# Last stage: the second octet's products in two blocks of four groups, each followed by its rests

**Profile.** How to read it: one execution, slowest core, us unless ns; L and a number is a source line. 1 busy time by engine, 2 the same in 40 slices (tenths; PEclk the granted TensorE clock), 3 DMA queues, 4 the chain that set the end, 5 groups by cost and what they waited for, 6 DMA issues and landing times.

```text
span 2653.4 us, 56690 instructions
## 1 busy us (share of the span) xinstructions
PE 2573.8 (97%) x21632; PEld 2177.3 (82%) x21632; DVE 2068.2 (78%) x3088; ACT 1508.4 (57%) x2558; POOL 840.9 (32%) x698
## 2 busy tenths in 40 slices
PE   8999799997999789999999999999999999999999
PEld 8999699997999668788787787887787887877777
DVE  5555687686556779888888888888988888888886
ACT  4444322213666556666666666666666666666665
POOL 0000354650000143343343343333433433433431
PEclk9999899998999989999999999999999999999999
DMA  6554000001556577777778778778777777787773
GB/s 238 194 193 166 36 1 1 1 1 72 194 200 221 190 209 221 222 210 208 218 210 229 220 210 218 215 206 235 222 203 222 209 210 220 206 219 209 208 215 104
DMA packets 279162, 476.60 MB, mean 180 GB/s; under 512 B 31496, under 2 KB 261896, under 8 KB 278792
## 3 DMA queue, kind: packets, MB, share of 16 engines
q1 hardware_dynamic: 264584, 447.65, 56.4%
q10 hardware_dynamic: 14336, 25.72, 4.2%
HBM read 319.09 MB, written 102.78 MB: 159 GB/s over the span
## 4 chain that ended last, share of the span: by engine, by line
PE 61%; DVE 1%; DMA 1%; SPq 1%; ACT 1%; issue 1%; ACTq 0%; POOL 0%; DVEq 0%; POOLq 0%
PE d_bank L1103 38%; PE d_bank L1519 13%; PE d_bank L1436 10%; DMA y<-y_spill 1%; DVE y L1389 0%; SPq L1129 0%; DVE y L1333 0%; ACT y L1282 0%; DVE d_y_res L1357 0%; ACT d_v L1281 0%; SPq L1181 0%; DVE d_stack L1348 0%; ACT y L1299 0%; DMA y<-y 0%; DMA d_blocks<-y 0%
## 5 line engine op out<-in xcount | busy, mean ns | idle before, releaser
L1103 PE MATMUL d_bank<-d_v,d_w_hi 128*128 128x448 f32 (+3 forms) x3808 | 1004.4, 358 | 0.3 <-ACT y L1299 0.2
L1299 ACT ACTIVATE y<-d_bank,par 128x448 f32<-128x448 f32 (+1 forms) x1120 | 593.2, 597 | 552.6 <-PE d_bank L1436 317.7
L1255 POOL CAST d_v<-d_v 64x896 fp32r<-64x896 f32 x448 | 528.5, 1180 | 1007.5 <-ACT y L1282 978.0
L1103 PEld LDWEIGHTS d_bank<-d_v,d_w_hi 128*128 128x128 f32 (+1 forms) x3808 | 663.4, 188 | 74.1 <-issue 42.1
L1103 PE MATMUL d_bank<-d_v,d_w_lo 128*128 128x416 f32 (+3 forms) x1904 | 626.5, 348 | 0.0
L1389 DVE TENSOR_SCALAR y<-d_bank,par 128x448 f32<-128x448 f32 x784 | 503.6, 677 | 129.8 <-PE d_bank L1436 75.4
L1519 PE MATMUL d_bank<-y,d_w_out 128*32 128x224 f32 x7168 | 367.5, 355 | 4.4 <-DVE y L1389 0.7
L1103 PEld LDWEIGHTS d_bank<-d_v,d_w_lo 128*128 128x128 f32 (+1 forms) x1904 | 338.8, 188 | 10.4
L1519 PEld LDWEIGHTS d_bank<-y,d_w_out 128*32 128x32 f32 x7168 | 210.0, 109 | 156.3 <-ACT y L1299 70.7
L1333 DVE SCALAR_TENSOR_TENSOR y<-y,coef 128x448 f32<-128x448 f32 x336 | 287.2, 881 | 16.9 <-DMA y<-y_spill 16.6
L1340 DVE TENSOR_TENSOR d_v<-y,d_v 128x448 fp32r<-128x448 f32 x336 | 201.7, 628 | 50.6 <-ACT y L1282 50.2
(11 more groups left out here) (128 smaller groups left out, 3481.5 us busy)
## 6 DMA issues: line engine op xcount, KB each, us to landing
y<-x_dram SPq DMA_DIRECT2D x84, 672.0 KB, 7.1
y<-y_spill SPq DMA_DIRECT2D x84, 672.0 KB, 9.2
y_spill<-c_y SPq DMA_DIRECT2D x28, 1792.0 KB, 6.3
d_x_res<-xr_dram SPq DMA_DIRECT2D x112, 448.0 KB, 6.4
out_dram<-d_res SPq DMA_DIRECT2D x224, 224.0 KB, 2.8
a_x<-x_dram SPq DMA_DIRECT2D x26, 1792.0 KB, 7.0
d_blocks<-y SPq DMA_DIRECT2D x444, 56.0 KB, 2.8
d_blocks<-y ACTq DMA_DIRECT2D x444, 56.0 KB, 2.8
```

Of the source, the lines that this page charges most:

```text
L1103: return nc.tensor.matmul(place_in(to, rows, cols), w, source, **flags)
L1255: nc.gpsimd.tensor_copy(two_rows_of_tiles(ring[half], WT, 2, r), two_rows_of_tiles(ring[half], tile, 2, r)).then_inc(mix_done, 1)
L1299: nc.scalar.activation(h[:, n % HB, cols], hid(k % OCT)[:, cols], ACT.Relu, bias=pv("hid_b")[:, k:k + 1]).then_inc(h_act, 1)
```

**Old kernel.**

| | before |
|---|---|
| time, median of three (range) | 2657.6 us (2652.8 to 2662.22) |
| the profiled execution: its time, its span | 2655.42 us, 2653.4 us |
| TensorE matmul busy | 2573.8 us (97%) |
| TensorE weight load busy | 2177.3 us (82%) |
| VectorE busy | 2068.2 us (78%) |
| ScalarE busy | 1508.4 us (57%) |
| mean granted TensorE clock | 0.987 |
| ScalarE's evictions (L1299) waiting for the rests (L1436) | 314.1 us in 111 waits |
| VectorE's evictions (L1389) waiting for the rests | 70.8 us in 79 waits |
| weight loads of the output products (L1519) waiting for ScalarE's evictions | 70.0 us in 220 waits |

**Computes.**

```python
perception = _perceive(x)                      # x and its 8 shifted copies: 9 * 1024 channels
per_g = perception.reshape(b, 64, 9 * 16, h, w)
hdn = relu(einsum('bmchw,mdc->bmdhw', per_g, w1) + b1)   # 144 -> 128 for each group
dx = einsum('bmdhw,mcd->bmchw', hdn, w2) + b2            # 128 -> 16
return x + dx.reshape(b, 1024, h, w)
```

**Modification.**

`second_mains` and `second_rests` become one function. For each set of four groups it issues the main products and then at once the rests of that set. In the fourth pass each block begins with the first halves of its two wrapped groups, then has the mains of its two others, a wait for the first halves' end, the second halves, a wait for their end, and the rests. Nothing else changes: ScalarE's and VectorE's programs, their waits and the output products stay as they are.

```diff
-            def second_mains(step):
+            def second_octet(step):
                 wraps = 2 * (step // CHUNKS) + 1 == KT - 1
-                for j in (0, 7, 1, 6) if wraps else ORDER:
-                    wait_evicted(step, j)
-                    main_products(step, 1, j)
-                if wraps:
-                    done = 8 * (step % CHUNKS)
-                    for js in PAIRS_WRAPPED:
+                done = 8 * (step % CHUNKS)
+                for two, js in enumerate(PAIRS_WRAPPED):
+                    if wraps:
                         for j in js:
                             wait_evicted(step, j)
                         half_products(step, js, (lower, upper), True)
-                    for n, js in enumerate(PAIRS_WRAPPED):
-                        pe.wait_ge(half_done, done + 2 * n + 2)
+                    for j in SETS[two]:
+                        if not wraps or j not in js:
+                            wait_evicted(step, j)
+                            main_products(step, 1, j)
+                    if wraps:
+                        pe.wait_ge(half_done, done + 4 * two + 2)
                         half_products(step, js, (upper, lower), False)
+                        pe.wait_ge(half_done, done + 4 * two + 4)
+                    rest_products(step, 1, two)
...
-            def second_rests(step):
-                for two in range(2):
-                    if 2 * (step // CHUNKS) + 1 == KT - 1:
-                        pe.wait_ge(half_done, 8 * (step % CHUNKS) + 6 + 2 * two)
-                    rest_products(step, 1, two)
...
                 first_mains(step)
-                second_mains(step)
-                second_rests(step)
+                second_octet(step)
                 second_phase(step)
```

**Predicted.** TensorE was taken to bound the last stage. Net +0.1 us a step over 112 steps (+11 us), the fourth pass's +14 us and -5 us for hidden switches summed to +20 us: 2677 us, range 2660 to 2694 us.

**After the run.** Change in run time: +2.2%.

The changed kernel takes 2716.9 us (2713.22 to 2720.7, 4 runs) against 2656.97 us for the kernel before in the same comparison. The ratio is 1.0225, with a 95% interval of 1.0206 to 1.0245: slower by some 60 us. The profiled execution took 2720.7 us, its span is 2718.7 us.

What follows compares the result with a forecast made beforehand.

Steps and rivals of the forecast that it cites:

- the main term: Added switches between 128-row mains and 32-row rests on TensorE: about 0.2 us a step before savings, over 112 steps.
- What bounds the stage: Last stage: TensorE bounds it, almost no slice under nine tenths busy; VectorE and ScalarE wait for its rest products.
- the price of a switch: TensorE, main to first rest 0.28 us, last rest to main 0.30 us, against 0.20 us: 0.08 + 0.10 us a pair.
- The same term again, in the fourth pass: Fourth pass, 28 steps: four further switches between 64-row and 128-row products may add 0.1 to 0.2 us in all.
- The waits for the end of the half products: Fourth pass: half products directly before a wait for their own end, twice a step, an estimated 0.2 us each.
- The gain at the output products: Start of output products: no wait for ScalarE's first half eviction, but a switch costs some 0.3 us anyway; 0.1 us won.
- VectorE's and ScalarE's earlier start: Evictions: VectorE's earlier start is slack in most steps; ScalarE's first half is long evicted before the output products, 0.1 us won.
- Extra switches hidden in steps where VectorE is late (-5 us): Steps where VectorE is late anyway: the extra switches are hidden there, -5 us in all.
- The strongest other way: Weight loads hide switches, 0.19 us at output products falls away: 112 steps bring 21 us, 2636 us; faster by over 0.3% 0.12.

**Why the prediction was wrong.**

The prediction was 20 us slower, 2677 us in a range up to 2694 us; the change made it 60 us slower. The direction was right; the price of the main term was half of what it is, and in the fourth pass about a fifth. In what follows mains are products on 128 rows, rests on 32 rows and halves on 64 rows, and a switch is a change between these.

- **What bounds the stage: right.** TensorE's own sequence does. In the first three passes the added intervals alone explain the step: four of 0.30 us in place of 0.20 us, less 0.08 us, is +0.32 us against 0.29 us measured.
- **The step that failed: the price of a switch.** The prediction took 0.08 and 0.10 us, the lengthening of the interval in which TensorE goes over from mains to rests or back. But the interval behind the first product of the new kind is longer too, about 0.3 us in place of 0.2 us, and it was so before the change (1820.27 to 1820.58). The runs give 0.19 us a switch: with two added in each step of three passes and the fourth pass left alone the kernel took 2679.02 us, with four 2710.58 us, beside 2659.3 us for the kernel before. Where in the step they stand made no difference: with two added and the inserted rests moved nine products later it took 2678.91 us. So the first three passes lost 0.29 us a step, not 0.1 us, and 24.6 us instead of about 8 us.
- **The same term again, in the fourth pass.** There the new order has six switches more than the old, since it also goes between 64-row halves and 128-row mains. The prediction gave the four of them that come on top 0.1 to 0.2 us in all, from no line of the trace. With four added in this pass alone, and no product right behind a wait for halves just issued, each of its steps took 0.76 us longer. Six are 1.14 us of the 1.40 us that a step lost.
- **The waits for the end of the half products: of the right size.** The prediction gave two of them 0.2 us each. In the changed kernel's fourth pass the 54 waits took 0.44 us on average, where the same switch took 0.31 us before, so 0.13 us each. Worked out the other way, what is left of the fourth pass after the switches is 1.40 - 1.14 + 0.08 = 0.34 us for two, 0.17 us each; no run had these two waits alone. With three waits for the product just ahead and no added switch a step took 0.86 us longer, but two of those stand between products of one kind, where a wait costs more.
- **The gain at the output products: right.** The interval before them went from 0.39 to 0.31 us, 0.08 us a step, where 0.1 us was foreseen. The waits for ScalarE fell from 70.0 us to 27.6 us, but idle time with nothing waited for rose from 5.5 to 35.5 us in their place: the switch takes that time anyway. VectorE's and ScalarE's earlier start brought little further.
- **Extra switches hidden in steps where VectorE is late (-5 us): hardly seen.** At 0.32 us a step 84 steps would lose 27 us, and they lost 24.6 us, so at most some 2 us were hidden. The output products' waits for VectorE were few to begin with (3.8 us in 8 waits before, 1.1 us in 2 after). It was not tried by itself.
- **The strongest other way, that weight loads hide the switches: wrong.** At a switch the weight loads no longer run one product ahead (the weights of the first rest are loaded from 1820.71 us on, when that rest itself starts), so they hide nothing.

The main cause of the 60 us is the number of switches on TensorE: two more a step in 84 steps and six more in 28, 336 in all, at 0.19 us each, 64 us. Off that goes 0.08 us in each of 112 steps, 9 us. On it go the two waits of 28 steps, 7 us at 0.13 us each. That makes an estimate of 62 us, beside 59.9 us between the medians and 62.4 us in the profiled stage from step 0's to step 111's output products.

The Trainium skill, "TensorEngine Tiling (Array Packing)", section "Tiling Modes", says: "Changing tiling mode (not just tile) drains the TensorE". The traces agree that a change costs time: around each of the two added in a step of the first three passes both intervals are longer, 0.30 and 0.31 us, and the profile names no wait there. They do not show a full drain: the last main before a rest is recorded for 0.37 us and the rest starts after 0.30 us, though the ends of these records are modelled. The Trainium skill, "TensorE: Matmul & The Clock Gate", section "Step-by-step: what each phase is for", explains that in a stream of matmuls the drain of one overlaps the fill of the next; a product's record here lasts 0.37 us while the next starts after 0.20 us, and at a switch more than half of that overlap is gone.

**What to carry to other kernels.**

Count the changes between products on 128 rows and products on 64 or 32 rows on a busy TensorE before reordering, and price one by both intervals around it, the one into the new kind of product and the one behind the first product of that kind. Grouping products by their number of rows was worth more here than having evictions start earlier: what waited for those evictions was worth 0.08 us a step. A term that occurs hundreds of times deserves a look at two neighbouring intervals, not one.

**What the runs showed of the hardware.**

A switch of TensorE between products on 128, 64 and 32 rows cost 0.19 us here, as two lengthened intervals of about 0.1 us each. A switch to or from 64 rows costs as much as one to or from 32 rows: four switches between 64 and 128 rows gave 0.76 us a step in the fourth pass, four between 32 and 128 rows 0.75 us in the others.

A wait for TensorE's own last product costs differently by where it stands: at a switch about 0.13 us (0.44 in place of 0.31 us), between products of one kind 0.23 and 0.10 us on two successive intervals, 0.33 us together. So a wait of this kind is best put where a switch stands anyway, or a few products later, as in the kernel before. The longer interval behind the first product is no mark of a switch alone: it also follows a wait within one kind (0.43, then 0.30 us).
